# Layer-0 experts: the last 512 tokens of experts 0 to 3 done as the stage's final units, first-layer units begun in attention's tail

**Profiler page.** One profiled execution on the slowest core, in us unless ns is written; L12 is line 12 of the kernel. 1 busy time (PEld: TensorE's weight loads), 2 busy tenths in 40 slices (PEclk: granted clock), 3 DMA queues, 4 the chain that ended last, 5 costly groups with the idle time before them and its releaser, 6 DMA issues. The chain is left out here.

```text
span 1046.7 us, 19121 instructions
## 1 busy us (share of the span) xinstructions
PE 907.9 (87%) x6022; PEld 596.6 (57%) x6022; DVE 733.8 (70%) x2088; ACT 645.3 (62%) x1435; POOL 531.1 (51%) x655
## 2 busy tenths in 40 slices
PE   5999888897789999977999899989999987963396
PEld 2444444443567888864556576656665754552296
DVE  5577777762667999986889778877896889444022
ACT  2465565543767888863766677777776766741165
POOL 4143626343023344300565867687678767951444
PEclk8699999965899999998999999999999989985599
DMA  5000000000184544500000000000000000001882
GB/s 173 1 2 1 2 3 21 2 22 1 42 237 107 132 110 114 125 2 1 2 2 1 2 1 2 2 1 2 2 1 2 1 2 1 2 1 51 285 281 88
DMA packets 31514, 47.72 MB, mean 46 GB/s; under 512 B 3804, under 2 KB 18673, under 8 KB 31424
## 3 DMA queue, kind: packets, MB, share of 16 engines
q1 hardware_dynamic: 29488, 43.42, 14.7%
q0 software_dynamic: 1504, 3.17, 0.8%
q10 hardware_dynamic: 432, 0.01, 0.0%
HBM read 40.25 MB, written 6.79 MB: 45 GB/s over the span
## 5 line engine op out<-in xcount | busy, mean ns | idle before, releaser
L1446 POOL TENSOR_SCALAR probs<-probs,rinv 128x128 f32<-128x128 f32 (+3 forms) x256 | 273.7, 1084 | 110.0 <-DVE rinv L1314 110.0
L1308 DVE CUSTOM_DVE_ANT_0 probs<-psum,adj 128x128 f32<-128x128 f32 (+3 forms) x256 | 122.2, 478 | 58.9 <-PE psum L1173 43.1
L1381 ACT ACTIVATE probs<-probs,rowmin 128x128 f32<-128x128 f32 (+3 forms) x256 | 141.6, 559 | 28.7 <-DVE rowmin L1308 27.5
L1390 ACT ACTIVATE pt<-psum 128x128 f32<-128x128 f32 (+3 forms) x256 | 98.3, 435 | 75.2 <-PE psum L1183 73.1
L796 ACT ACTIVATE pT<-psum 128x1024 f32<-128x1024 f32 (+3 forms) x128 | 89.8, 701 | 72.4 <-PE psum L588 71.3
L1173 PE MATMUL psum<-k_sb,q_sb 64*128 64x256 f32 (+3 forms) x512 | 111.1, 487 | 21.6 <-DVE rowmin L1308 21.0
L726 DVE TENSOR_REDUCE top<-psum 128x2 f32<-128x256 f32 (+3 forms) x128 | 102.8, 818 | 27.4 <-PE psum L576 27.1
L1297 DVE MAX8 top<-w 128x8 f32<-128x131 f32 (+3 forms) x208 | 103.2, 496 | 4.6
L1704 ACT ACTIVATE m_hid<-psum,b1t 128x512 f32<-128x512 f32 x128 | 84.2, 688 | 33.9 <-PE psum L1560 32.2
L1647 DVE TENSOR_TENSOR m_hid<-m_hid,r_share 128x1024 f32<-128x1024 f32 x64 | 85.6, 1337 | 24.7 <-ACT m_hid L1704 18.6
L1183 PEld LDWEIGHTS psum<-ident,probs 128*128 128x128 f32 x640 | 68.3, 141 | 58.2 <-POOL probs L1446 32.5
(11 more groups left out here) (281 smaller groups left out, 1854.2 us busy)
## 6 DMA issues: line engine op xcount, KB each, us to landing
r_share<-shares SPq DMA_DIRECT2D x14, 1024.0 KB, 7.3
s_wb<-in_w_all SPq DMA_DIRECT2D x23, 514.5 KB
sorted_x<-blank SPq DMA_DIRECT2D x1, 2967.0 KB, 19.1
s_xg<-sorted_x SPq DMA_DIRECT2D x23, 129.0 KB, 3.0
r_w1s<-in_w SPq DMA_DIRECT2D x16, 128.0 KB, 6.1
r_w2s<-in_w SPq DMA_DIRECT2D x16, 128.0 KB, 6.9
r_share<-shares SPq DMA_DIRECT2D x8, 256.0 KB, 3.4
x_tok<-in_x SPq DMA_DIRECT2D x4, 256.0 KB, 3.9
```

The costliest lines, as they stand in the source:

```text
L1308: dve.tensor_tensor_reduce(probs[:, k, 0:K], s_bank[h][:, 0:K], adj[:, OFF[i]:OFF[i] + K], 1.0, FLOOR, ALU.add, ALU.min, rowmin[:, k:k + 1 ...
L1381: act.activation(probs[:, k, 0:K], probs[:, k, 0:K], ACT.Exp, bias=rowmin[:, k:k + 1], scale=-1.0, accum_out=rsum[:, k:k + 1]).then_inc(ex ...
L1390: act.activation(pt[:, (2 * n + h) % 4, 0:K], t_bank[h][:, 0:K], ACT.Copy).then_inc(pt_ready, 1)
L1446: pool.tensor_scalar(probs[:, k, 0:K], probs[:, k, 0:K], rinv[:, k:k + 1], None, ALU.mult).then_inc(normed, 1)
```

**Starting point.**

| | before |
|---|---|
| median of 3 runs | 1043.94 us (1041.4 to 1045.41) |
| the profiled execution's own time | 1048.45 us |
| its span | 1046.7 us |
| PE busy | 907.9 us (87%) |
| DVE, ACT, POOL busy | 733.8, 645.3, 531.1 us |
| granted TensorE clock, mean | 0.921 |

**Computes.**

```python
def _L0_ffn_ref(hidden_states, router_w, router_b, w1, b1, w2, b2):
    E, K = 16, 4                                   # w1: 128 x 256 for each expert
    logits = hidden_states @ router_w + router_b
    probs = jax.nn.softmax(logits, axis=-1)
    topw, topi = jax.lax.top_k(probs, K)
    topw = topw / jnp.sum(topw, axis=-1, keepdims=True)
    combine = jnp.sum(jax.nn.one_hot(topi, E) * topw[..., None], axis=2)
    x, c = hidden_states.reshape(b * s, h), combine.reshape(b * s, E)   # 2048 tokens, h = 128
    def body(acc, expert):
        w1e, b1e, w2e, b2e, ce = expert
        hmid = jax.nn.gelu(x @ w1e + b1e, approximate=False)
        return (acc + (hmid @ w2e + b2e) * ce[:, None], None)
...
x = x + _L0_attn_ref(_layernorm(x), ...)
x = x + _L0_ffn_ref(_layernorm(x), ...)
x = x + _L1_attn_ref(_layernorm(x), ...)
x = x + _L1_ffn_ref(_layernorm(x), ...)            # top-1 of 8 experts, tokens sorted by expert
```

**Change tried.**

- Experts 0 to 3 leave out their last 512 tokens at first. These four units become the final units of the stage; the shares that they need have a buffer of their own (`share_end`).
- Experts 2 and 3 get places of their own for their split weights, and for the first 1536 tokens a load of shares that doesn't wait for the last 512 tokens.
- The bias product (b2 times the shares) is the first one in each accumulator bank, where it had been added later.
- The first layer of the first two units (expert 0, tokens 0 to 1023) runs in four pieces in attention 0's tail, with three of the four gelus and one scaling.
- The last router's root is taken by GpSimd instead of ScalarE and VectorE; the steps of this router are spread over the opening's units.
- The results of the first 1536 tokens are turned back during the last units, in the accumulator banks themselves.
- The blank rows are filled at the start of attention 1. The raw query, key and value weights of layer 1 come one after the other through one buffer, and some router steps in attention 0 come at other places.

```diff
                 if p == 9 and u == 2 and 1 <= b <= B:
                     out.append(("out", b - 1))
-                if p == 1 and u == 0 and 2 <= b <= B:
+                if p == 5 and u == 0 and 2 <= b <= B:
                     out.append(("xr", b - 2))
                 if p == 9 and u == 0 and 2 <= b <= B:
                     out.append(("lg", b - 2))
-                if p == 5 and u == 2 and 2 <= b <= B:
+                if p == 13 and u == 2 and 2 <= b < B or p == 5 and u == 2 and b == B:
                     out.append(("ct", b - 2))
                 if p == 15 and 2 <= U < NU + 2:
@@ -602,6 +599,32 @@
                                         skip_group_check=True)
                     mm_.then_inc(pv_done, 1)
+                UNIT_AT = {282: (0, 0), 286: (0, 1), 288: (1, 0), 296: (1, 1)}
+                def pe_unit(pe, n, f):
+                    if f == 0:
+                        pe.wait_ge(reduced, NS // 2)
+                        pe.wait_ge(R.w_split, 2)
+                        pe.wait_ge(R.xt_split, 2 * n + 2)
+                    bank, rows, cols = s_bank[2 * n + f], slice(f * P, (f + 1) * P), slice(n * N, (n + 1) * N)
+                    pe.matmul(bank[:], R.w1_hi[:, 0, rows], R.xt_hi[:, cols], start=True, stop=False)
+                    pe.matmul(bank[:], R.w1_lo[:, 0, rows], R.xt_hi[:, cols], start=False, stop=False)
+                    pe.matmul(bank[:], R.w1_hi[:, 0, rows], R.xt_lo[:, cols], start=False, stop=True).then_inc(R.hidden, 1)
+                def act_unit(act, n, f):
+                    act.wait_ge(R.hidden, 2 * n + f + 1)
+                    act.activation(R.hid[:, n, f, :], s_bank[2 * n + f][:], ACT.Gelu,
+                                   bias=b1t0[:, f:f + 1]).then_inc(R.hid_full, 1)
+                def dve_unit(dve, n):
+                    dve.wait_ge(R.share_in[0], 16 * (n + 1))
+                    dve.wait_ge(R.hid_full, 2 * n + 2)
+                    h = R.hid[:, n, :, :]
+                    dve.tensor_tensor(h, h, R.share[:, 0, n, :].unsqueeze(1).to_broadcast([P, I0 // P, N]),
+                                      ALU.mult).then_inc(R.scaled, 1)
@@ -624,6 +647,8 @@
                                 pe_pv(pe, (s - PV_LAG) // NT)
                             for use in fills_at(s):
                                 pe_fill(pe, use)
+                        if s0 in UNIT_AT:
+                            pe_unit(pe, *UNIT_AT[s0])
@@ -746,6 +771,8 @@
                         if s < NS and s % 2 == 0:
                             dve_max(dve, s)
                         dve_route(dve, s)
+                        if s == 292:
+                            dve_unit(dve, 0)
@@ -821,6 +848,8 @@
                         b, l = divmod(s, UNITS * ITEMS)
                         if 2 <= b <= B and l == 18:
                             R.act_exp(act, b - 2)
+                        if s in (283, 288, 292):
+                            act_unit(act, *{283: (0, 0), 288: (0, 1), 292: (1, 0)}[s])
@@ -931,11 +961,16 @@
...
-                        load_attention(sp, 1)
+                        sp.dma_start(attn_weights[1][3][:], a["wo1"]).then_inc(w_loaded[1], 16)
...
+                        for part, name in enumerate(("wq1", "wk1", "wv1")):
+                            if part:
+                                sp.wait_ge(w1_split, SPLITS // 3 * part)
+                            w = a[name] if part == 2 else a[name].rearrange("c h d -> c (h d)")
+                            sp.dma_start(raw[:], w).then_inc(raw_loaded, 16)
                         for q in range(B - 1):
                             sp.wait_ge(f_act, act_no["ct", q])
                             R.sp_shares(sp, q)
@@ -1471,6 +1506,11 @@
                             pool_penalty(pool, n // PAIRS + 1)
                 with nc.Block() as block:
+                    @block.sync
+                    def _(sp):
+                        sp.dma_start(sorted_x[:, :].rearrange("(n p) w -> p n w", p=P),
+                                     blank[:].unsqueeze(1).to_broadcast([P, SLOTS_L1 // P, 2 * C + 2])).then_inc(vacant, 16)
@@ -1506,10 +1546,17 @@
                 def s_(name):
                     return at.enter_context(nc.semaphore(f"m0_{name}"))
+                w1_hi = sbt("w1_hi", [P, 4, I], F32R)
+                w1_lo = sbt("w1_lo", [P, 4, I], F32R)
+                w2_hi = sbt("w2_hi", [P, 4, NF, C], F32R)
+                w2_lo = sbt("w2_lo", [P, 4, NF, C], F32R)
+                share_end = sbt("share_end", [P, 4, 512])
...
-                hid = sbt("hid", [P, HB, NF, 512])
+                hid, hidden, hid_full, scaled = R.hid, R.hidden, R.hid_full, R.scaled
@@ -1533,48 +1578,69 @@
                 o_bank = banks[4:8]
-                OPENING = [(e, e, k) for e in range(2) for k in range(LAST)] + [(e, e, LAST) for e in range(2)]
-                def unit(t, n):
-                    if isinstance(t, int) and t == 0 and n < len(OPENING):
-                        return (n, *OPENING[n], n % HB)
-                    u, k = n // CH % 2, n % CH
-                    e = t * 2 + n // CH
-                    return e * CH + k, e, u, k, k % HB
+                KEPT = 4
+                FRONT = 2 * LAST
+                LASTP = E // 2 - 1
+                def unit(t, m):
+                    if isinstance(t, int):
+                        if t < KEPT // 2 and m >= FRONT:
+                            return unit(t + 1, m - FRONT)
+                        if t < KEPT // 2:
+                            n = t * FRONT + m
+                            return n, t * 2 + m // LAST, m // LAST, m % LAST, n % HB
+                        if t == LASTP and m >= 2 * CH:
+                            e = m - 2 * CH
+                            return UNITS - KEPT + e, e, e % 2, LAST, e % HB
+                    u, k = m // CH % 2, m % CH
+                    e = t * 2 + m // CH
+                    return e * CH + k - KEPT, e, u, k, k % HB
+                def w1_at(e, u, rows):
+                    if isinstance(e, int) and e < 2:
+                        return R.w1_hi[:, e, rows], R.w1_lo[:, e, rows]
+                    if isinstance(e, int) and e < KEPT:
+                        u = e
+                    return w1_hi[:, u, rows], w1_lo[:, u, rows]
+                def w2_at(e, u, f):
+                    if isinstance(e, int) and e < 2:
+                        return R.w2_hi[:, e, f, :], R.w2_lo[:, e, f, :]
+                    if isinstance(e, int) and e < KEPT:
+                        u = e
+                    return w2_hi[:, u, f, :], w2_lo[:, u, f, :]
                 def pe_first(pe, t, m):
                     n, e, u, k, s = unit(t, m)
                     if k == 0:
                         pe.wait_ge(R.w_split, e * 4 + 2)
...
                 def pe_bias(pe, k):
                     if k == 0:
                         pe.wait_ge(comb_back, 32)
-                    pe.matmul(o_bank[k][:], b2_e[:], comb_e[:, k, :], start=False, stop=False, skip_group_check=True)
+                    if k == LAST:
+                        pe.wait_ge(comb_copied, 1)
+                        pe.wait_ge(comb_late, 16)
+                    pe.matmul(o_bank[k][:], b2_e[:], comb_e[:, k, :], start=True, stop=False, skip_group_check=True)
                 def pe_back(pe, k):
                     pe.wait_ge(y_ready, k + 1)
-                    if k == 0:
-                        pe.wait_ge(hid_full, LEAD + UNITS * NF)
                     for i in range(TC):
                         cols = slice(i * P, (i + 1) * P)
-                        mm = pe.transpose(h_bank[k][:, cols], y[:, k, cols], ident[:])
+                        mm = pe.transpose(o_bank[k][:, cols], y[:, k, cols], ident[:])
                     mm.then_inc(y_back, 1)
-                def pe_pair(pe, t, last):
-                    for m in range(2 * CH):
-                        if not last or m + LOOK < 2 * CH:
+                def pe_pair(pe, t, count, after=0):
+                    for m in range(count):
+                        if m + LOOK < count + after:
                             pe_first(pe, t, m + LOOK)
+                        if isinstance(t, int) and t == 0 and m == 1:
+                            pe_turn_last(pe)
+                        if isinstance(t, int) and t == 0 and m == 2:
+                            pe_logits_last(pe)
+                        if isinstance(t, int) and t == 0 and m < LAST:
+                            pe_bias(pe, m)
                         pe_second(pe, t, m)
-                        if isinstance(t, int) and t == 0 and m == 1:
+                        if isinstance(t, int) and t == 0 and m == FRONT - 1:
                             pe_comb_last(pe)
-                        if isinstance(t, int) and t == 1 and m < CH:
-                            pe_bias(pe, m)
+                        if isinstance(t, int) and t == 1 and m == FRONT - 1:
+                            pe_bias(pe, LAST)
```

(155 more changed lines are left out.)

132 lines of the change are left out of this document (62 added, 70 removed).

**Outcome.** The kernel now needs 1.6% less time.

| | before | after |
|---|---|---|
| median (range) | 1042.67 us (1039.3 to 1045.41, 4 runs) | 1027.14 us (1026.91 to 1029.02, 4 runs) |
| the profiled execution's own time | 1048.45 us | 1027.24 us |
| its span | 1046.7 us | 1025.4 us |
| granted TensorE clock, mean | 0.921 | 0.941 |

The ratio is 0.984, with a 95% interval of 0.9813 to 0.9867: 15.5 us faster by the medians. The ratios in this text compare fast runs alone and are not the quotients of the medians beside them. The profiled execution of before was a long one, so its span overstates the gain: 21.3 us.

The account below looks back on a forecast made before the run. TensorE was taken to set the time where the change acts. Opening 8, tail 0 and turnings 1 us, less 1 us for a tight load, made 8 us: 1036 us, with a range of 1029 to 1043 us.

Parts of the forecast that it names:

- attention 0's body: Attention 0 ahead of its tail: the prediction gave its router steps and raw weights' loads no term in the sum.
- the units in attention's tail: Attention 0's tail: two first layers (2.7 us) move in, delaying it about 2.5 us at half clock; worth near zero.
- The blank fill: Experts' opening: moving the 2.97 MB fill elsewhere was counted among the changes expected to bring 8 of 11 us back.
- The opening: Opening of the first layer's experts: some 11 us lost, of which 8 us were expected back.
- a tight load: Load of expert 4's shares: expected to be tight and to cost 1 us of the gain.
- The feared waits: Opening: TensorE's waits for bias data and VectorE's for GpSimd's root could hold it just as long; with tail delay, 1046 us.
- The final turnings: Last units of the experts' stage: folding three of four final turnings into them saves about 1 us.

**Why the prediction was right in direction and short by half.**

The change made the kernel 15.5 us faster in its first comparison (1042.67 to 1027.14 us, ratio 0.984, 0.9813 to 0.9867), and 13.5 us in a second one (1045.93 to 1032.45 us, ratio 0.988, 0.984 to 0.9921). Forecast were 8 us, 1036 us with a range of 1029 to 1043; the first median lies below that range and the second within it. What the forecast had wrong are two terms: the changes to attention 0's body, which it left out of its sum and which brought some 4.6 us, and the units in attention's tail, which it put at zero and which brought 1 to 1.75 us.

**The main cause is the experts' opening.** With the last 512 tokens of experts 0 to 3 put at the end, no unit of the opening waits for the last router's shares, and those tokens no longer hold the buffer into which expert 2's shares are loaded. The stage from the first expert matmul to attention 1 takes 200.84 us before and 189.79 us after, and in eight traces of seven programs it is 200.8 to 201.6 us wherever the old opening stands and 189.6 to 192.1 us wherever the new one does; 2.34 of the 11.05 us belong to the units begun in the tail. TensorE does 209 matmuls in the first 54 us instead of 175; VectorE's wait for shares falls from 5.6 to 0.5 us, TensorE's wait for VectorE's low parts from 7.1 to 1.4 us, and the idle time of 3.36 us is gone. The blank fill isn't behind this: moved alone, it left the time (1044.26 us beside 1044.23) and an idle time of 3.37 us as they were. The deferral wasn't run apart from the rest of the new opening (the buffers of experts 2 and 3, their early load of shares, the bias order, the root on GpSimd), so what each of these brings isn't separated.

**The opening: right.** About 11 us were read as lost and 8 expected back, less 1 for a tight load. With nothing moved into the tail, TensorE did 210 matmuls in the first 54 us against 175, and 35 x 0.227 = 7.9 us. The feared waits were there but short: 0.8 us for the bias data on TensorE, 1.8 us for GpSimd's root on VectorE.

```profile
PE psum L1672 <- DMA m_comb_e<-shares: 0.8, 1, 0.8
```

```profile
DVE r_xn L296 <- POOL r_rs L282: 1.8, 1, 1.8
```

The first is TensorE's and the second VectorE's row of waits in the changed kernel, total us, times, longest us.

**The final turnings (transposing the results back during the last units): right.** About 1 us was forecast. From the last copy of the results on ScalarE to attention 1 it takes 467.18 - 463.74 = 3.44 us before and 446.96 - 444.41 = 2.55 us after.

```profile
463.74 0.60 ACT L1743 ACTIVATE m_y<-psum 128x512 f32<-128x512 f32 x1 [0.79 <-PE psum L1576]
...
467.18 0.87 DVE L1222 BATCH_NORM_STATS2 st<-x_tok 128x6 f32<-128x128 f32 x4
```

```profile
444.41 0.60 ACT L1802 ACTIVATE m_y<-psum 128x512 f32<-128x512 f32 x1 [3.70 <-PE psum L1642]
...
446.96 0.88 DVE L1257 BATCH_NORM_STATS2 st<-x_tok 128x6 f32<-128x128 f32 x4
```

The first pair is the timeline before, the second the timeline after.

**The units in attention's tail: the step failed.** They were held to delay the tail by 2.5 us and so to be worth nothing. Measured, they lengthen it by 0.59 us (9.43 against 8.84 us with the tail left empty) and shorten the experts' stage by 2.34 us (189.79 against 192.13): 1.75 us gained. In the trace of the changed kernel with the router's steps put back, the clock rose later and the tail took 10.41 us, which leaves 0.95 us. The times are too wide to show either (1028.89 us, 1027.31 to 1032.16, with the tail left empty). Two things had been left out. The transposes waited for ScalarE and VectorE anyway, 0.81 and 0.97 us, and the matmuls fill those waits. And the clock rose in their midst; in the changed kernel's first trace the first of them take 0.63 us, those from 252.4 us on 0.39 us, and attention's output product 1.16 us instead of 2.07. The tail was costed at half clock, though the added work was what changed the clock.

**Attention 0's body: left out of the sum, and the larger miss.** The shifted router steps and the raw weights' loads were taken as worth nothing. Both alone in the kernel before gave 1040.25 us beside 1045.93, ratio 0.9956 (0.993 to 0.9982), some 4.6 us. The steps' places alone gave 0.9997 (0.9971 to 1.0023), and undone in the changed kernel they left it at 0.9919 (0.9881 to 0.9957). The traces show where the places save: in one stretch of attention 0, the same work at full clock, it is 69.1 us with the old places and 66.3 to 66.4 us with the new ones, however the raw weights are loaded, as TensorE's waits of 3.8 us for the scores that GpSimd masks are gone. Why the places alone show no gain in the times stays open; with the old places the clock rose again late in attention 0 in two of three traces, and that gives some of the loss back.

Another part of the 9.54 us that the first two traces differ by in attention 0 is chance: 2.47 us are there by its first output transposes, since the clock rose at about 44 us in one and 36 us in the other, and the changed program's own second trace is 2.67 us late at that place. In its two traces about 78 and 106 matmuls ran ahead of that rise. The Trainium skill ("TensorE: Matmul & The Clock Gate", Part 1) says that the window behind the clock's gate doesn't start anew with a kernel, so that the same kernel sees a different number of slow matmuls from run to run; the two traces agree with that. Idle times of TensorE don't settle where the clock falls: before, it fell behind an idle time of 0.92 us at 208 us, but behind the same 0.92 us it held in the changed kernel with the old places.

Sum of what was measured: 7.9 (opening) + 0.9 (turnings) + 1.75 (tail) + 4.6 (attention 0) = 15.2 us, beside 15.5 and 13.5. That it comes so close to 15.5 is partly luck, as the last term may be anything from 1.9 to 7.3 us and the one before it was 0.95 us in another trace.

**The blank fill.** Its 2.97 MB landed in 19.1 us among the shares and weights and in 11.6 us at the start of attention 1. The Trainium skill ("Trainium Kernel Development and Optimization", Key Constraints) says that transfers of all queues run on the same 16 DMA engines and interleave. The longer landing agrees, but the opening's waits stayed the same without it (6.1 us for shares): moved alone, the fill changed the time by a ratio of 1.0035 (1.0 to 1.0071). What it would cost beside the new opening's loads wasn't run.

**What to carry to other kernels.**

When a stage opens with work that hangs on the last result of the stage before, put that work at the stage's end and open with what is ready: here an opening rearranged in that way brought about half of the gain, since TensorE was full in the rest of the stage. Work put into a latency-bound tail should be costed against the waits there and at the clock that it will bring, not at the clock of the emptier tail; when the clock rises can differ between executions. When one stage of a trace is several microseconds faster with little changed in it, profile the same program twice before looking for a reason: here two traces of one program differed by 3.98 us in that stage, and by 0.15 us in the stage that mattered. Follow equal milestones through the traces of all variants, and check the clock column against the durations of equal matmuls.

**What was unexpected of the hardware.**

TensorE's clock was at half for stretches inside attention 0 that differ between executions of the same work. By the durations of its matmuls it rose, to stay up for at least 80 us, at about 36 us in four of eight traces, at about 42 us in two and at about 44 us in two, one of these the second trace of the changed program, whose first trace has 36 us. In five of the eight the clock column reads 1.00 all the way up to that rise, so the column doesn't show this half clock. About 185 us it fell once more in one of the two traces of the changed program. In the tail, first-layer matmuls between the transposes brought the clock from 1.2 to 2.4 GHz about 251.4 us, some 6 us ahead of the first expert matmul; before, it stayed at half until 269 us, after the experts had begun at 266.3 us.
